# Seven edge sorts in place of eight in a message-passing kernel

### What does this kernel compute?

```python
m = gelu(h_E @ m0_w + m0_b)          # 16384 x 512 -> 256
m = gelu(m @ m1_w + m1_b)
m = gelu(m @ m2_w + m2_b)
dh = segment_sum(m, src_idx, num_segments=512) / 30.0
h = layer_norm(h_V + dh, ln1_g, ln1_b)
# a node network follows (256 -> 1024 -> 1024 -> 256), and a second graph layer
# whose sum over edges needs how often each pair (src, dst) occurs:
# attn_out = segment_sum(x1[dst] * x1[src], dst)
```

### Which lines change?

The 30 sorted blocks are divided into seven sorts, three of five blocks, three of four and one of three. The number of chunks stays 30, the number of tiles goes from 144 to 141. Since a sort of five blocks is complete one block later, chunks 0 to 23 are prepared one block later than before; block 29 prepares two chunks (23 and 24), and from chunk 24 on each stands where it stood. The sum of chunk 22 stands behind layer 2 of block 29, that of chunk 23 behind layer 1 of block 30. The rank columns are now 4 x 7 x 20 = 560, more than one PSUM bank holds, so the two ranking matmuls become four, and VectorE's scan and its rank addition become two instructions each. The points at which the counts are taken out of PSUM move with the chunks.

```diff
-SORT_BLOCKS = (4,) * 6 + (3,) * 2
+SORT_BLOCKS = (5,) * 3 + (4,) * 3 + (3,)
...
-COUNT_AFTER = (6, 13, 20, NQ - 6)
+COUNT_AFTER = (6, 12, 17, NQ - 6)
...
-        LAG_PREP, LAG_SUM = 5, 6
+        LAG = 5
+        TWO_AT = 29
...
+        def slot(q):
+
+            return q + LAG + (q < TWO_AT - LAG)
+
+        SLOTS = {b: [q for q in range(NQ) if slot(q) == b] for b in range(NBLK - 1)}
+        LATE = min(q for q in range(NQ) if slot(q) >= NBLK - 1)
+        COUNTS_OUT_AT = tuple(slot(q) + 2 for q in COUNT_AFTER[:-1])
...
@@ sync
-                if b >= LAG_PREP - 1:
-                    reload(b - LAG_PREP + 1)
-            for q in range(NBLK - LAG_PREP + 1, NQ):
+                for q in SLOTS.get(b + 1, []):
+                    reload(q)
+            for q in range(LATE, NQ):
                 reload(q)
...
@@ scalar
                 gelu_0(b + 1, 0)
-                if b >= LAG_PREP:
-                    round_sorted(b - LAG_PREP)
+                for q in SLOTS[b][0:1]:
+                    round_sorted(q)
                 gelu_2(b, 0)
                 gelu_2(b, 1)
                 gelu_0(b + 1, 1)
+                for q in SLOTS[b][1:]:
+                    round_sorted(q)
...
@@ vector, count_groups
-                idx(nc.vector.tensor_tensor_scan(up_to[:].rearrange("p g s c -> p (g s c)"),
-                                                 same_sort[:].rearrange("p g s c -> p (g s c)"), ps[:, RANK], 0.0,
-                                                 ALU.mult, ALU.add))
+                for j in range(2):
+                    idx(nc.vector.tensor_tensor_scan(two_groups(up_to, j), two_groups(same_sort, j), rank_bank(j), 0.0,
+                                                     ALU.mult, ALU.add))
...
@@ vector, rank_rows
-                idx(nc.vector.tensor_tensor(rank[:], ranks, up_to[:], ALU.add))
+                for j in range(2):
+                    idx(nc.vector.tensor_tensor(two_groups(rank, j), rank_bank(2 + j), two_groups(up_to, j), ALU.add))
...
@@ vector, the loop over the blocks
-                q = b - LAG_PREP
+                q = SLOTS[b][0] if SLOTS[b] else -1
...
                     direct_hots(*divmod(b - HOTS_AT, TB))
+                if b == TWO_AT:
+                    prepare(SLOTS[b][1])
...
@@ tensor
-                nc.tensor.matmul(ps[:, RANK], all_ones[:], group_hot[:].rearrange("p g s c -> p (g s c)"), start=True, stop=True)
-                last = nc.tensor.matmul(ps[:, RANK + 1], not_before[:], group_hot[:].rearrange("p g s c -> p (g s c)"),
-                                        start=True, stop=True)
+                for j, weights in ((0, all_ones), (1, all_ones), (2, not_before), (3, not_before)):
+                    hots = group_hot[:, 2 * (j % 2):2 * (j % 2) + 2].rearrange("p g s c -> p (g s c)")
+                    last = nc.tensor.matmul(rank_bank(j), weights[:], hots, start=True, stop=True)
...
                 layer_1(b)
+                if b == TWO_AT + 1:
+                    sum_sorted(SLOTS[TWO_AT][0])
                 layer_0(b + 1, 0)
...
                 layer_2(b)
+                if b == TWO_AT:
+                    sum_sorted(SLOTS[b - 1][0])
                 layer_0(b + 1, 1)
-                if b >= LAG_SUM:
-                    sum_sorted(b - LAG_SUM)
+                for q in SLOTS.get(b - 1, [])[b - 1 == TWO_AT:] if b != TWO_AT else ():
+                    sum_sorted(q)
```

More of the change, by code:

```diff
@@ L47 @@
 SORT_TILES = tuple(n * TB + NC - 1 for n in SORT_BLOCKS)
+GROUPS_KEPT = (SORTS - 1) * TILES + SORT_TILES[-1]
 CHUNKS = [(s, c, min(CHUNK, SORT_TILES[s] - c * CHUNK)) for s in range(SORTS) for c in range(-(-SORT_TILES[s] // CHUNK))]
@@ L50 @@
 PADS = NC - 1
+PLACES = (SORTS - 1) * COLS_SORT + SORT_BLOCKS[-1] * TB
 D1_FIRST = KD - 6
 HOTS_AT = NBLK - 12
-COUNT_AFTER = (6, 13, 20, NQ - 6)
+COUNT_AFTER = (6, 12, 17, NQ - 6)
 COUNTS = len(COUNT_AFTER) + 1
@@ L106, in gnn_kernel @@
         group_row = sb("group_row", [P, NC, SORTS])
-        tile_no = sb("tile_no", [P, SORTS, TB, CHUNK])
-        tile_past = sb("tile_past", [P, 3, SORTS, TB, CHUNK])
+        tile_no = sb("tile_no", [P, SORTS, TILES])
+        tile_past = sb("tile_past", [P, 3, SORTS, TILES])
         rank = sb("rank", [P, NC, SORTS, COLS_SORT])
@@ L164, in gnn_kernel @@
         no_weight = sb("no_weight", [P, P], FP16)
-        tile_group = sb("tile_group", [P, SORTS, TB, CHUNK], I32)
-        place = sb("place", [P, SORTS * COLS_SORT], I32)
+        tile_group = sb("tile_group", [P, GROUPS_KEPT], I32)
+        place = sb("place", [P, PLACES], I32)
         direct_src = sb("direct_src", [P, len(DIRECT) * TB])
@@ L245, in gnn_kernel @@
         ps = ctx.enter_context(nc.psum_tensor("ps", [P, 8, 512], F32))
-        SUM, RANK = 4, 6
+        SUM, RANK = 4, 4
         group_both = ps[:, SUM:SUM + NC]
@@ L270, in row, with rank_bank @@
             return rows[:, at + lo:at + lo + (n or size)]
+        def rank_bank(j):
+            return ps[:, RANK + j, 0:2 * SORTS * COLS_SORT]
         def product_rows(c):
@@ L374, in wait @@
                 eng.wait_ge(s, value)
-        LAG_PREP, LAG_SUM = 5, 6
+        LAG = 5
+        TWO_AT = 29
         FIRST_PADS = 3
-        COUNTS_OUT_AT = tuple(q + LAG_SUM + 1 for q in COUNT_AFTER[:-1])
+        def slot(q):
[3 more added lines that the diff above has]
+        COUNTS_OUT_AT = tuple(slot(q) + 2 for q in COUNT_AFTER[:-1])
         def bank_x(b):
@@ L482, in _ @@
                       allow_small_or_imprecise_dtypes=True)
-            pool.iota(tile_no[:], [[0, SORTS], [CHUNK, TB], [1, CHUNK]], base=0, channel_multiplier=0,
+            pool.iota(tile_no[:], [[0, SORTS], [1, TILES]], base=0, channel_multiplier=0,
                       allow_small_or_imprecise_dtypes=True).then_inc(consts, 1)
@@ L808, in group_edges, with two_groups @@
                                             ALU.add))
+            def two_groups(x, j):
+                return x[:, 2 * j:2 * j + 2].rearrange("p g s c -> p (g s c)")
             def count_groups():
@@ L838, in group_tiles @@
                 for g in (1, 2, 3):
-                    at = group_at[one, g].rearrange("p (s a b) -> p s a b", a=1, b=1).to_broadcast([1, SORTS, TB, CHUNK])
+                    at = group_at[one, g].rearrange("p (s a) -> p s a", a=1).to_broadcast([1, SORTS, TILES])
                     idx(nc.vector.tensor_tensor(tile_past[one, g - 1], tile_no[one], at, ALU.is_ge))
@@ L843, in group_tiles @@
                 idx_wait()
-                idx(nc.vector.tensor_tensor(tile_group[one], tile_past[one, 0], tile_past[one, 2], ALU.add))
+                past_1_2, past_3 = (tile_past[one, i].rearrange("p s t -> p (s t)")[:, 0:GROUPS_KEPT] for i in (0, 2))
+                idx(nc.vector.tensor_tensor(tile_group[one], past_1_2, past_3, ALU.add))
             def rank_rows():
-                ranks = ps[:, RANK + 1].rearrange("p (g s c) -> p g s c", g=NC, s=SORTS)
                 first = group_row[:].rearrange("p g (s a) -> p g s a", a=1).to_broadcast([P, NC, SORTS, COLS_SORT])
@@ L860, in place_edges @@
                 idx_wait()
-                nc.vector.tensor_copy(place[:], place_f[:]).then_inc(placed, 1)
+                nc.vector.tensor_copy(place[:], place_f[:, 0:PLACES]).then_inc(placed, 1)
             def pad_rows():
@@ L963, in rest_x0, with hots, prepare @@
                                         ALU.subtract).then_inc(x_lo_done if k % 2 else x0_lo_done, 1)
+            def hots(q):
+                hot_src(q)
+                for t in range(CHUNK):
+                    hot_dst(q, t)
+            def prepare(q):
+                hots(q)
+                rest_sorted(q)
             rest_w(0)
@@ L1502, in groups_of @@
                 _, groups = nc.values_load_multi_w_load_instructions(
-                    tile_group[0:1, sort, c, 0:n], engines=[mybir.EngineType.PE], min_val=0, max_val=NC - 1)
+                    tile_group[0:1, sort * TILES + c * CHUNK:sort * TILES + c * CHUNK + n], engines=[mybir.EngineType.PE], min_val=0, max_val=NC - 1)
                 return groups
```

### Where does the old version spend its time?

One profiled execution on the slowest core, in us unless ns is written; L12 is line 12 of the kernel. 1 busy time (PEld: TensorE's weight loads), 2 busy tenths in 40 slices (PEclk: granted clock), 3 DMA queues, 4 the chain that ended last, 5 costly groups with the idle time before them and its releaser, 6 DMA issues.

```text
span 587.8 us, 8621 instructions
## 1 busy us (share of the span) xinstructions
PE 574.4 (98%) x3043; PEld 487.9 (83%) x3043; DVE 461.8 (79%) x792; ACT 369.2 (63%) x566; POOL 226.1 (38%) x212
## 2 busy tenths in 40 slices
PE   7999999999999999999999999999999999999995
PEld 6788888888888888888888888888888889677863
DVE  4996497778778887788998889879866566898767
ACT  5876786777778767777776678767366344221342
POOL 4065677556666544545544555530000010200101
PEclk9999999999999999999999999999999999999999
DMA  8265487385576627556553875323163304000001
GB/s 292 85 202 195 144 286 220 101 285 172 172 204 209 205 89 248 155 160 209 165 182 117 322 241 176 115 91 84 54 261 134 124 28 144 0 2 0 1 0 37
DMA packets 34505, 86.88 MB, mean 148 GB/s; under 512 B 3872, under 2 KB 23200, under 8 KB 29856
## 3 DMA queue, kind: packets, MB, share of 16 engines
q1 hardware_dynamic: 27264, 67.09, 36.3%
q0 software_dynamic: 6912, 19.10, 8.6%
q10 hardware_dynamic: 288, 0.13, 0.1%
HBM read 66.69 MB, written 19.62 MB: 147 GB/s over the span
## 4 chain that ended last, share of the span: by engine, by line
PE 86%; DVE 8%; ACT 2%; issue 2%; POOL 1%; DMA 1%; POOLq 0%; ACTq 0%
PE ps L1417 28%; PE ps L1477 10%; PE ps L1635 7%; PE ps L1483 5%; PE ps L1459 5%; PE ps L1520 5%; PE ps L1455 5%; PE ps L1454 4%; PE ps L1597 3%; PE ps L1676 2%; PE ps L1522 2%; PE ps L1762 1%; PE ps L1647 1%; PE ps L1666 1%; DVE hi_pack L920 1%
## 5 line engine op out<-in xcount | busy, mean ns | idle before, releaser
L503 POOL DMA_INDIRECT sorted_rows<-m,place x120 | 167.1, 1393 | 150.7 <-ACT m L565 122.7
L548 ACT ACTIVATE m_hi<-ps,cols 128x512 fp32r<-128x512 f32 x128 | 88.6, 692 | 66.7 <-PE ps L1417 40.7
L889 DVE TENSOR_TENSOR m_lo<-m_out,m_hi 128x512 fp32r<-128x512 f32 x128 | 88.4, 692 | 50.6 <-ACT m_out L550 47.8
L1417 PE MATMUL ps<-x_lo,w_hi 128*128 128x512 f32 x244 | 95.4, 391 | 0.0
L1417 PE MATMUL ps<-x_hi,w_hi 128*128 128x512 f32 x244 | 95.4, 391 | 0.0
L1417 PE MATMUL ps<-x_hi,w_lo 128*128 128x512 f32 x244 | 95.1, 390 | 0.0
L550 ACT ACTIVATE m_out<-ps,cols 128x512 f32<-128x512 f32 x128 | 88.5, 691 | 0.0
L763 DVE TENSOR_TENSOR x_lo<-x_raw,x_hi 128x1024 fp32r<-128x1024 f32 x62 | 73.1, 1218 | 5.4 <-ACT x_hi L542 5.4
L1477 PE MATMUL ps<-w_lo,m_hi 128*128 128x256 f32 x256 | 64.2, 283 | 0.0
L1477 PE MATMUL ps<-w_hi,m_hi 128*128 128x256 f32 x256 | 64.0, 282 | 0.0
L565 ACT ACTIVATE m<-m_in 128x512 f32<-128x512 f32 x64 | 39.5, 635 | 38.9 <-DVE m_in L902 38.9
(11 more groups left out here) (252 smaller groups left out, 1143.0 us busy)
## 6 DMA issues: line engine op xcount, KB each, us to landing
x_raw<-in_edges_dram SPq DMA_DIRECT2D x31, 1024.0 KB, 6.1
sorted_raw<-sorted_rows SPq DMA_DIRECT2D x24, 647.5 KB, 4.5
sorted_raw<-sorted_rows SPq DMA_DIRECT2D x6, 518.0 KB, 4.0
d_w<-in_d_dram SPq DMA_DIRECT2D x3, 1024.0 KB, 8.9
d_w<-in_d_dram SPq DMA_DIRECT2D x1, 3072.0 KB, 9.7
rows<-in_rows_dram SPq DMA_DIRECT2D x1, 2176.0 KB, 8.3
sorted_rows<-m,place POOLq DMA_INDIRECT x120, 4.7
w_raw<-in_w_dram SPq DMA_DIRECT2D x4, 256.0 KB, 5.5
```

The source lines that it names most:

```text
L503: pool.indirect_dma_start(out=sorted_d, out_offset=bass.IndirectOffsetOnAxis(ap=place[:, at:at + 1], axis=0), in_=m2[:, b % 2, t], in_offs ...
L548: nc.scalar.activation(out_hi[:, m], ps[:, bank], ACT.Gelu, bias=col(bias, m)).then_inc(hi_signal, 1)
L889: nc.vector.tensor_tensor(lo[:, m], m_out[:, m], hi[:, m].bitcast(F32), ALU.subtract).then_inc(done, 1)
L1417: last = nc.tensor.matmul(out, left, right, start=(k == 0 and i == 0), stop=(k == KE - 1 and i == 2))
```

### What were the times without the change?

| what | before |
|---|---|
| time, median of 3 runs | 590.27 us (589.01 to 590.64) |
| the profiled execution: its own time | 589.99 us |
| its span | 587.8 us |
| TensorE (PE) busy | 574.4 us (98%) |
| VectorE (DVE) busy | 461.8 us (79%) |
| ScalarE (ACT) busy | 369.2 us (63%) |
| GpSimd (POOL) busy | 226.1 us (38%) |
| chain that ended last | PE 86%, DVE 8%, ACT 2%, issue 2% |
| matmuls of the sorted tiles, L1520 and L1522 | 144 each |

### Faster or slower?

The edit cost 0.51% of the run time.

| what | after |
|---|---|
| time, median of 6 runs | 592.70 us (592.17 to 593.22) |
| kernel before beside it, median of 6 runs | 589.53 us (589.01 to 590.64) |
| ratio | 1.0051, 95% interval 1.0038 to 1.0064 |
| the profiled execution: its own time | 592.70 us |
| its span | 590.9 us |

The kernel became about 3 us slower. These are lines of the page after: span, busy time of each engine, the granted TensorE clock in 40 slices, and the chain's shares.

A forecast was written before the change was run, and what follows sets the result against it. The prediction took TensorE to bound the kernel from block 0 to block 30. Its terms summed as 590.27 - 0.7 - 0.5 + 0.35 = 589.4 us, with a range of 588.3 to 590.9 us.

The forecast's parts named there:

- I expect no stall, because that sum also delays the need for layer 1's low parts: Blocks 29 and 30: VectorE's 22.7 us, with the second chunk's 3.8 us, fits under TensorE's 23.6 plus 1.8 us.
- 0.354 us a tile: TensorE's chain, blocks 0 to 30: a five-tile chunk begins at 375.85, the next layer 1 at 377.62, so 1.77 / 5.
- The way to slower that was named: Block 30: layer 2 waits for low parts behind VectorE's second chunk; up to 2.1 us back, 591.5 us; slower given 0.08.
- Two tiles fewer in the loop, 0.7 us: Chunks summed before the loop's last layer 0: two tiles go, 2 x 0.354 = 0.7 us off the path.
- One tile fewer in the tail, 0.5 us: Chunk 26, where VectorE leads: a fifth of its work is 0.6 us; 0.5 taken, as ScalarE may be nearly as late.
- The beginning, 0.35 us more: VectorE's scan over 560 columns: 0.1 us by width, 0.25 us for second instruction, wider additions and split rank addition.

### Why was the prediction wrong?

**The main cause.** The prediction expected no stall in blocks 29 and 30, and the change as a whole 0.9 us faster. It came out 3.2 us slower (592.70 against 589.53 us), because the sum of chunk 23, moved behind layer 1 of block 30, took with it the reading of its five group numbers into TensorE's registers, which the matmuls' PSUM addresses need. That reading takes 2.7 us (a load of 1.23 us, then 0.28 us for each number). At this place it could not begin before VectorE had done the low part for layer 1's last two products, 0.8 us ahead of their end, so TensorE had next to nothing queued behind which to hide it and stood for 2.09 us. The first product behind the wait was slower by 0.27 us, and TensorE's clock then fell to the lower level (granted clock 0.50, that is 1.2 GHz) for some 3 us, which made the next five tiles and the next layer 0 another 1.55 us longer: 3.9 us in all. With only the reading moved ahead of layer 1, the changed kernel took 589.22 us against 589.34 us before (ratio 0.9995, interval 0.9986 to 1.0005): the whole loss was gone. With only this sum moved in the kernel before, it took 593.31 us: the whole loss was there, without any other part of the change.

**The step that failed** is "I expect no stall, because that sum also delays the need for layer 1's low parts". It looked for the stall only where VectorE's work might be late. On VectorE it was right: with the reading moved ahead, block 30's first low part for layer 2 was done at 394.47 us and its product began at 396.35 us, without a wait. But a chunk's sum was priced by its matmuls alone, 0.354 us a tile, and its reading was put at nothing. That price was read where the sum stood behind 12 matmuls of a layer 0, which hid the 2.7 us of the reading; reading the numbers twice made the wait grow from 2.09 to 5.09 us. The price held only for the place at which it was read.

**The way to slower that was named**, layer 2 waiting for VectorE's second chunk with up to 2.1 us, did not happen. Its time, 591.5 us, was near the measured one by chance. The forecast also started from 590.27 us, the median of three executions before, where six gave 589.53: against that the change itself was off by 4 us.

**Two tiles fewer in the loop, 0.7 us**: the price of a tile held, but the loop kept little of it. With the reading moved ahead of layer 1, from the first layer 0 inside the loop to the end of the last one it took 371.32 us (29.70 to 401.02), before 371.57 us (29.65 to 401.22): 0.25 us less. Most of what is missing shows at two places that lost their cover: the first product of chunk 22, now behind layer 2, is 0.49 us from the next in place of 0.23, and the last two products of block 30's layer 1, which used to have a sum ahead of them, take 0.55 us in place of 0.45. No run moved these two alone.

**One tile fewer in the tail, 0.5 us**: mis-sized; 0.1 us came. Without the wait, the tail took 22.45 us (401.02 to 423.47), before 22.58 us (401.22 to 423.80). Counted from the end of the last layer 0, VectorE had chunk 26 ready 0.7 us sooner, but the second low part behind it then waited 0.44 us for ScalarE's gelu, as the trace shows. The prediction had named ScalarE as nearly as late; it was as late.

**The beginning, 0.35 us more**: right, 0.29 us by the traces. The scan took 1.37 us in place of 1.22, the rank addition 0.81 in place of 0.69.

With the reading out of the way the change is thus worth 0.1 us by the medians and 0.3 us by the spans (587.5 against 587.8 us): no difference that these runs can tell from none.

### What carries over to other kernels?

When a piece of work is moved to another place in an engine's program, move the price too: look at what stood ahead of it and hid its register reads and waits, and whether the new place has that cover. A semaphore wait that ends late just ahead of the new place takes the cover away. Read dynamic addresses into registers well ahead, where the engine still has a queue of matmuls; with the reading ahead of layer 1, the moved sum cost nothing beyond its tiles. And a wait that the profile calls "issue" ahead of an instruction with a dynamic address is to be looked for in the engine's own uncounted instructions before another engine is blamed: asked for by source line, the trace lists them with their times.

### What did the runs show of the hardware?

Reading numbers into TensorE's registers took, in the changed kernel, one load for each chunk (30 loads, 0.34 to 1.58 us, median 1.23) and then 0.28 us for each number, for a register operation of 0.15 us, a range check of 0.02 us and the time between them. For a chunk of five these pairs are the larger half, 1.4 of some 2.7 us, and the whole is more than the chunk's matmuls (1.77 us). No run here leaves the range check out.

The reading runs beside matmuls that are already queued: with nine extra products of 1.96 us put into the idle time of 2.09 us, only 0.18 us was left idle, and the sum began 2.14 us behind layer 1 in place of 2.09. The Trainium skill (Perfetto Trace Analysis, "Sequencer Loop") says that a sequencer pushes engine instructions into a queue and starts to execute control instructions in microcode; the trace agrees, by that 0.18 us.

TensorE's clock fell after a single idle time of 2.09 us (1.97 us in the kernel before with the sum moved) that followed some 350 us of dense matmuls at a granted clock of 1.00. It fell not in the idle time but about 1 us behind its end, with the third tile, and it was back at 2.4 GHz before layer 2. An idle time of 0.18 us at the same place left the clock at 1.00. Read by itself the slow stretch would look like slow tiles; it is part of the price of the wait, 1.6 of 3.9 us by the traces.

The fall may not come in every execution. A stretch such as the profiled one takes about 0.003 off an execution's mean granted clock (an estimate: 3.4 us of 590.9 at half the clock, from the windows). Five of the six executions of the changed kernel had means of 0.994 to 0.996; the sixth, of 592.17 us, had 0.999. Of the four with the sum moved in the kernel before, three had 0.994 or 0.995, and the fourth, of 591.42 us, had 0.998. Only the profiled executions show where the clock was low.

The beginning differs by as much as 1.2 us between the profiled executions of the changed kernel and of the three made from it: the first layer 0 inside the loop began at 29.18 to 30.36 us. The difference arises among the first products of block 0: the first two took 0.85 to 1.22 us, later pairs 0.45, and between one and three pairs were slow. The spacing is that of the lower clock level, but the granted clock of the page reads 1.00 there, so the cause stays open. That is why the stretches above are measured from that layer on, or within a block, and not from the span's start.
